# An audio tower on one core: the expert combine cut into twelve groups, six row buffers, and three setup edits

## The chip, the core and the metric

The kernel runs on one core of a Trainium2 chip. The metric is the device time of one execution in microseconds (us); of several runs the median is given. TensorE does the matrix products, VectorE, ScalarE and GpSimd the rest, and SyncE (SP) issues most of the DMAs. In the rows PE is TensorE, DVE is VectorE, ACT is ScalarE, POOL is GpSimd.

## The reference, cut to what matters

```python
h = tok(x, W, b)                         # two-way moving average, projection: (4, 750, 256)
h = h + attn0(layernorm(h), Wq, Wk, Wv)  # one head, rotary, causal
u = layernorm(h)
# dense path: 16 causal heads, then a gated unit with 1024 hidden
hd  = u + rmsnorm(heads(u) @ wo) * attn_norm_w
ffn = silu(hd @ w1) * (hd @ w3) @ w2
dense = hd + rmsnorm(ffn) * ff_norm_w
# sparse path: the best 2 of 8 experts per row
topw, topi = top_k(softmax(u @ router_w), 2)
eo = (silu(u @ ew1[e]) * (u @ ew3[e])) @ ew2[e]
sparse = rmsnorm(sum_k topw[k] * eo[topi[k]]) * moe_norm_w
h = h + dense + sparse
h = h + windowed_heads(layernorm(h)) @ Wout   # 16 rotary heads, 128 keys back
h = h + quantised_mlp(layernorm(h))           # rounded weights and activations, gelu
```

There are 3000 rows (4 batches of 750) of 256 columns, kept in fast memory as 24 tiles of 125 rows. Products that need fp32 accuracy are made as three products of high and low halves (split3).

## The kernel before

Stages follow each other, each in one or two blocks; a block gives every engine its own instruction list and ends in a barrier over all engines. In order: stage_tok_attn (letter a in tile names), stage_heads for the causal heads and the router (b), stage_ffn (c), stage_heads for the windowed heads (d), stage_quantised (e), and the store of the output. The edges between engines are semaphore counts written out by hand; each engine runs its list in order.

**stage_heads** (line 578) has a setup block, which loads and splits weights, and a main block. In the setup block (line 807) VectorE waits for all loads and scales the weights (line 853). In the main block the batches are pipelined by a list of steps with due times (class Trips). The first step is "norm": VectorE takes the statistics, GpSimd raises them to -1/2 (line 1173), VectorE writes six normalised tiles u (line 1247), and TensorE transposes them. After the first root GpSimd fills three constants (lines 1176 to 1180): zeros and ones in v_ext (125 x 1536 and 125 x 96), and three rows of ones in k_st (3 x 12000).

**stage_ffn** (line 1500) has one block of four parts.

1. Units 0 to 7 of the dense path. A unit is one quarter of the hidden width for 500 rows; six groups of 500 rows make 24 units. In unit n TensorE makes head(n) (up products) and tail(n-1) (down products); ScalarE makes silu and the high halves; VectorE gates the product (line 1904) and makes the low halves (line 1908). SP issues first the weights of the first quarter, then the rows hd, then the other quarters, two constants (half, ff_w, semaphore const_in), more rows and the eight experts' weights. ScalarE makes the weights' high halves (line 1751), VectorE their low halves (line 1898); VectorE's first instruction is preceded by a wait for const_in. The constants are used by finish(c), which scales 500 rows by their root and adds them to h (lines 1920, 1891); its root is GpSimd's (line 1850).
2. The expert loop over 54 tiles of 128 rows sorted by expert. Step j of TensorE is U(j+1), Dn(j-1), T2(j), T1(j+3): up products, down products, and two transposes. T1 (line 1685) turns the rows that SP loads (x_rows, line 1607) into one of four buffers. U first reads the expert's weight offset into a register. In SP's list x_rows(j+4) stands before out_rows(j), which stores the tile's output (line 1611) after ScalarE's copy:

```python
for j in range(SLOT_TILES):
    if j + 4 < SLOT_TILES:
        x_rows(j + 4)
    out_rows(j)
```

3. Units 8 to 23. In units 8 to 13 GpSimd issues 48 gathers (line 1867), eight per unit in its list, without a wait between them: for each of the 24 tiles the two expert outputs of each row. In units 15, 16, 17, 19, 20 and 21 one of six groups of four tiles is combined: VectorE mixes the two rows (lines 1930, 1933), ScalarE squares (line 1785), VectorE makes the variance, GpSimd the root (moe_root, line 1854), VectorE scales (line 1949) and adds to h (line 1891), each scaling linked to its add by a semaphore. All of it stands in VectorE's list behind the unit and ahead of the next one. In units 10, 14, 18 and 22 GpSimd's list has, behind that unit's gathers, the root of a dense group, and VectorE's list variance and finish.
4. A block of its own (give_back, line 91) in which GpSimd clears the stage's 53 semaphores.

The engine names of part 3 apply to both versions; only the numbers of groups and their units differ.

Of the kernel before, what the change touches and what calls it, by code (L numbers as in the profile page):

```python
# [70 lines left out]
class Memory:  # L71
# [100 lines left out]
def stage_tok_attn(nc, keep, io, h, ident, identb, scratch, cleared):  # L172

    with ExitStack() as stack:
# [37 lines left out]
        zeroed = m.sem("a_zeroed")  # L212
# [9 lines left out]
        load = m.sem("a_load")  # L222
        set_wT = m.sem("a_set_wT")
        set_hi = m.sem("a_set_hi")
        set_lo = m.sem("a_set_lo")
        set_scale = m.sem("a_set_scale")
        set_const = m.sem("a_set_const")
# [37 lines left out]
        block = stack.enter_context(nc.Block())  # L265
# [295 lines left out]
        keep.shared.close(c)  # L561

# [15 lines left out]
def stage_heads(nc, keep, io, h, ident, identb, local, routing=None, scratch=None):  # L578
# [9 lines left out]
    with ExitStack() as stack:  # L588
# [214 lines left out]
        with ExitStack() as inner:  # L803
# [3 lines left out]
            block = inner.enter_context(nc.Block())  # L807
# [55 lines left out]
            if not local:  # L863
                @block.gpsimd
                def _(pool):
# [6 lines left out]
        block = stack.enter_context(nc.Block())  # L872
# [623 lines left out]
GATHERS = 6  # L1496
MOE_AT = {15: 0, 16: 1, 17: 2, 19: 3, 20: 4, 21: 5}


def stage_ffn(nc, keep, io, h, ident, routing, scratch, cleared):  # L1500
    names = ("const_in made_hi made_lo moe_in up_mm down_mm silu gated g_hi "
             "g_lo sq ve rms_ok h_upd t1 xhi xlo U_mm s_silu s_mul t2 ghi glo D_mm ocp mixed m_sq m_ve m_rms "
             "scaled linked").split()
    with ExitStack() as stack:
        m = Memory(nc, stack, keep)
        s = {n: m.stage_sem(f"c_{n}") for n in names}
        for n, many in (("w_in", SL + E_N), ("hd_in", 2), ("x_in", 4), ("o_out", 4)):
            s[n] = [m.stage_sem(f"c_{n}{k}") for k in range(many)]
# [5 lines left out]
def ffn_program(nc, keep, io, h, ident, routing, scratch, cleared, s):  # L1514

    with ExitStack() as stack:
# [67 lines left out]
        def _(sp):  # L1584
# [19 lines left out]
            def x_rows(j):  # L1604
                if j >= 4:
                    sp.wait_ge(s["t1"], j - 3)
# [756 lines left out]
```

## Time and profile before

| | |
|---|---|
| median of 3 runs | 2019.85 us (2017.98 to 2026.34) |
| profiled execution, its own time | 2026.32 us |
| its span, first to last instruction | 2024.5 us |
| mean granted TensorE clock | 0.857 |
| busy: PE, DVE, ACT, POOL | 1484.2, 1161.9, 703.6, 311.4 us |
| feed-forward stage, first DMA issue to last update of h | 929.8 to 1407.3 us |
| of it the expert loop's transposes | 1021.0 to 1215.0 us |

The page's busy time is a share of the whole span. In the timeline a row with xN is a run of N instructions of one kind, its length is from the first one's start to the last one's end, and the brackets give the idle time of that engine before it and what ended it.

### The profile page before, as it was taken

The numbers are of one execution on the slowest core, as the hardware profiler recorded it, in microseconds if no ns is written. First come the engines' busy times: TensorE is split into PE (matmuls) and PEld (weight loads), VectorE is DVE, ScalarE is ACT, GpSimd is POOL, SyncE is SP. The second block draws the span as 40 slices with busy tenths as digits, with TensorE's granted clock in tenths as the row PEclk, the third lists the DMA queues.
The fourth block names the chain that finished last, engine by engine and source line by source line (L and its number), as shares of the span: only waits on it lengthen the run. The fifth ranks groups of instructions, "written<-read, shape, count | busy, mean of one in ns | idle before, by whom it ended". The sixth has DMA issues, their size and how long they took to land. (4 is left out here: it accounts for less than half of the span.)

```text
span 2024.5 us, 32403 instructions
## 1 busy us (share of the span) xinstructions
PE 1484.2 (73%) x10894; PEld 1159.3 (57%) x10894; DVE 1161.9 (57%) x2480; ACT 703.6 (35%) x1409; POOL 311.4 (15%) x222
## 2 busy tenths in 40 slices
PE   3578855989789788883978779585258988997353
PEld 2577744566466465542866668474246867785223
DVE  3666545766756767733633332275655766665774
ACT  0122221444444444442533332242022333343491
POOL 0111104112021023000000005600402010100111
PEclk8788876889889789895989999798677999899777
DMA  2000005234142152107112223300154152411001
GB/s 88 0 1 1 0 27 155 60 109 107 32 144 74 32 163 74 32 1 235 58 65 77 70 71 82 95 1 23 62 138 138 48 144 59 136 36 46 0 0 61
DMA packets 100032, 139.01 MB, mean 69 GB/s; under 512 B 30171, under 2 KB 88929, under 8 KB 99745
## 3 DMA queue, kind: packets, MB, share of 16 engines
q1 hardware_dynamic: 86433, 122.92, 20.8%
q0 software_dynamic: 12672, 13.45, 2.5%
q8 instruction: 93, 1.52, 0.3%
q10 hardware_dynamic: 768, 0.58, 0.1%
q14 instruction: 66, 0.54, 0.1%
HBM read 74.96 MB, written 61.27 MB: 67 GB/s over the span
## 5 line engine op out<-in xcount | busy, mean ns | idle before, releaser
L1143 ACT ACTIVATE b_probs<-b_ps 125x500 f32<-125x500 f32 (+1 forms) x352 | 187.4, 568 | 154.0 <-PE b_ps L1019 137.7
L1393 DVE TENSOR_REDUCE b_neg<-b_ps 125x1 f32<-125x500 f32 (+3 forms) x304 | 183.7, 645 | 77.8 <-PE b_ps L985 67.1
L979 PE MATMUL b_ps<-b_k_st,b_q_st 96*125 96x500 bf16 (+3 forms) x512 | 151.3, 340 | 48.9 <-DMA b_k_st<-scratch_stacks 21.9
L1143 ACT ACTIVATE d_probs<-d_ps 125x504 f32<-125x504 f32 (+1 forms) x176 | 100.5, 589 | 164.4 <-PE d_ps L1019 161.4
L1015 PE MATMUL b_ps<-b_q_st,b_k_st 99*125 99x500 bf16 (+3 forms) x512 | 147.9, 341 | 12.5 <-ACT b_probs L1143 10.2
L1393 DVE TENSOR_REDUCE d_neg<-d_ps 125x2 f32<-125x504 f32 (+2 forms) x176 | 116.7, 679 | 57.8 <-PE d_ps L982 50.8
L979 PEld LDWEIGHTS b_ps<-b_k_st,b_q_st 96*125 96x125 bf16 x512 | 74.3, 150 | 89.9 <-DVE b_neg L1393 30.1
L167 PE MATMUL c_ps<-c_hd,c_dw_hi 128*128 128x500 f32 x192 | 78.6, 410 | 64.2 <-DVE c_ag L1904 34.1
L979 PE MATMUL d_ps<-d_k_st,d_q_st 96*125 96x252 bf16 (+2 forms) x384 | 97.9, 289 | 33.7 <-DMA d_k_st<-scratch_stacks 29.8
L1015 PE MATMUL d_ps<-d_q_st,d_k_st 99*125 99x252 bf16 (+2 forms) x384 | 92.8, 278 | 16.0 <-ACT d_probs L1143 7.3
L1015 PEld LDWEIGHTS b_ps<-b_q_st,b_k_st 99*125 99x125 bf16 x512 | 69.2, 147 | 56.3 <-ACT b_probs L1143 39.0
L1038 PE MATMUL b_ps<-b_probs,b_v_ext 125*32 125x238 f32 (+6 forms) x1408 | 100.5, 401 | 0.2
L982 PE MATMUL d_ps<-d_mask_q,identb 125*125 125x252 bf16 (+2 forms) x384 | 95.0, 281 | 0.0
L167 PE MATMUL c_ps<-c_ew_hi,c_g_hi 128*128 x216 | 81.5, 377 | 17.1 <-issue 12.3
L1867 POOL DMA_INDIRECT c_rows<-scratch_slot_out,slot x48 | 59.9, 1248 | 218.7 <-DMA scratch_slot_out<-c_obufs 204.4
L1019 PE MATMUL d_ps<-d_mask_k,identb 125*125 125x252 bf16 (+2 forms) x384 | 90.6, 272 | 0.0
L979 PEld LDWEIGHTS d_ps<-d_k_st,d_q_st 96*125 96x125 bf16 x384 | 55.8, 148 | 48.6 <-DMA d_k_st<-scratch_stacks 30.1
L1019 PE MATMUL b_ps<-b_mask_k,identb 125*125 125x125 bf16 x384 | 82.6, 232 | 0.0
L167 PEld LDWEIGHTS c_ps<-c_hd,c_dw_hi 128*128 128x128 f32 x192 | 38.1, 198 | 73.3 <-DVE c_dw_lo L1898 30.5
L985 PE MATMUL b_ps<-b_mask_q,identb 125*125 125x125 bf16 x384 | 77.9, 236 | 0.0
L168 PE MATMUL c_ps<-c_hd,c_dw_hi 128*128 128x500 f32 x192 | 77.7, 405 | 0.0
L169 PE MATMUL c_ps<-c_hd,c_dw_lo 128*128 128x500 f32 x192 | 77.4, 403 | 0.0
(371 smaller groups left out, 4073.1 us busy)
## 6 DMA issues: line engine op xcount, KB each, us to landing
scratch_stacks<-b_part SPq DMA_DIRECT2D x48, 375.0 KB, 4.7
scratch_stacks<-d_part SPq DMA_DIRECT2D x48, 375.0 KB, 4.4
b_q_st<-scratch_stacks SPq DMA_DIRECT2D x16, 562.5 KB, 5.1
b_k_st<-scratch_stacks SPq DMA_DIRECT2D x16, 562.5 KB, 6.8
d_q_st<-scratch_stacks SPq DMA_DIRECT2D x16, 562.5 KB, 4.9
d_k_st<-scratch_stacks SPq DMA_DIRECT2D x16, 562.5 KB, 6.5
c_xrows<-scratch_slots SPq DMA_DIRECT2D x54, 128.0 KB, 2.0
c_ew_raw<-in_L_ffn_ew_dram SPq DMA_DIRECT2D x24, 256.0 KB, 6.5
```

The lines of the kernel that those rows point to most:

```text
L167: eng.matmul(out, lhs[0], rhs[0], start=first, stop=False)
L168: eng.matmul(out, lhs[0], rhs[1], start=False, stop=False)
L169: return eng.matmul(out, lhs[1], rhs[0], start=False, stop=last)
L979: mm = pe.matmul(out, q_st[0:STACK, hh, i * TT:(i + 1) * TT], k_st[0:STACK, hh, k0:k0 + n], start=True, stop=True)
L982: mm = pe.matmul(out, identb[:TT, :TT], mask_q[:, mc:mc + n], start=False, stop=True, skip_group_check=True)
L985: mm = pe.matmul(out[:, n - TT:n], identb[:TT, :TT], mask_q[:], start=False, stop=True, skip_group_check=True)
L1015: mm = pe.matmul(out, k_st[0:ROWS, hh, j * TT:(j + 1) * TT], q_st[0:ROWS, hh, q0:q0 + n], start=True, stop=True)
L1019: mm = pe.matmul(out[:, 0:w], identb[:TT, :TT], mask_k[:, 0:w], start=False, stop=True, skip_group_check=True)
L1038: mm = pe.matmul(ps[32 * e:32 * e + 32, 4 + bank, a0 - s0:a1 - s0], v_ext[:, j, g * HG + e, :], probs[:, (g * NT + j) % 2, e, a0 - q0:a1 - ...
L1143: act.activation(dst, second_out(x, unit), ACT.Exp).then_inc(c["exp"].sem, 1)
L1393: dve.tensor_reduce(dst, ps[:TT, bank, 0:per * n].rearrange("p (m n) -> p m n", n=n), AX_X, ALU.max, negate=True).then_inc(free_sem(t, p), 1)
L1867: pool.indirect_dma_start(rows[k][:, i], None, scratch["slot_out"], bass.IndirectOffsetOnAxis(ap=slot[:, k, i:i + 1], axis=0))\
```

## The change

Row buffers go from four to six (XB). The combine goes from six groups of four tiles to twelve of two (GT = 2), in units 10 to 21; gathers are issued three groups in unit 8 and one group in each of units 9 to 17, on six semaphores used twice. In moe_finish both tiles are scaled, then both added. The wait for const_in moves from VectorE's first instruction to the first finish. The three fills of stage_heads move from the main block to the setup block; there GpSimd also clears the semaphores of the stage before (seven of stage a in the first head stage, 55 of stage c in the second), and give_back is gone. Every block is made with no_gpsimd_drain=True.

```diff
-    def give_back(self, sems):
-        with self.nc.Block() as block:
-            @block.gpsimd
-            def _(pool):
-                for sem in sems:
-                    pool.sem_clear(sem)
...
-            if not local:
-                @block.gpsimd
-                def _(pool):
+            @block.gpsimd
+            def _(pool):
+                pool.memset(k_st[STACK:ROWS], 1.0).then_inc(set_const, 1)
+                pool.wait_ge(set_const, 1)
+                pool.memset(v_ext[:, :, :, HD:2 * HD], 0.0).then_inc(set_const, 1)
+                pool.wait_ge(set_const, 2)
+                pool.memset(v_ext[:, :, :, HD:HD + 1], 1.0).then_inc(set_const, 1)
+                for sem in used:
+                    pool.sem_clear(sem)
+                if not local:
                     pool.memset(ones[:], 1.0)
...
-        block = stack.enter_context(nc.Block())
+        block = stack.enter_context(nc.Block(no_gpsimd_drain=True))
...
-                    if isinstance(t, int) and t == -1:
-
-                        pool.memset(v_ext[:, :, :, HD:2 * HD], 0.0).then_inc(set_const, 1)
-                        pool.wait_ge(set_const, 1)
-                        pool.memset(v_ext[:, :, :, HD:HD + 1], 1.0).then_inc(set_const, 1)
-                        pool.wait_ge(set_const, 2)
-                        pool.memset(k_st[STACK:ROWS], 1.0).then_inc(set_const, 1)
-                        pool.wait_ge(set_const, 3)
...
-GATHERS = 6
-MOE_AT = {15: 0, 16: 1, 17: 2, 19: 3, 20: 4, 21: 5}
+GATHERS = 12
+GT = NTILES // GATHERS
+GOT = 6
+GATHER_AT = {8: range(0, 3), **{n: range(n - 6, n - 5) for n in range(9, 18)}}
+MOE_AT = {n: n - 10 for n in range(10, 22)}
+XB = 6
...
             def x_rows(j):
-                if j >= 4:
-                    sp.wait_ge(s["t1"], j - 3)
-                sp.dma_start(xrow[j % 4], scratch["slots"][bass.ds(row_of(j), P)]).then_inc(x_in[j % 4], 16)
+                if j >= XB:
+                    sp.wait_ge(s["t1"], j - XB + 1)
+                sp.dma_start(xrow[j % XB], scratch["slots"][bass.ds(row_of(j), P)]).then_inc(x_in[j % XB], 16)
...
-            for j in range(4):
+            for j in range(XB):
                 x_rows(j)
             hd_rows(2)
             hd_rows(3)
             for j in range(SLOT_TILES):
-                if j + 4 < SLOT_TILES:
-                    x_rows(j + 4)
+                if j + XB < SLOT_TILES:
+                    x_rows(j + XB)
                 out_rows(j)
...
             for n in range(PRE_UNITS, UNITS):
-                if n < PRE_UNITS + GATHERS:
-                    g = n - PRE_UNITS
-                    for i in range(g * CT, (g + 1) * CT):
+                for g in GATHER_AT.get(n, ()):
+                    for i in range(g * GT, (g + 1) * GT):
                         for k in range(2):
                             pool.indirect_dma_start(rows[k][:, i], None, scratch["slot_out"],
                                                     bass.IndirectOffsetOnAxis(ap=slot[:, k, i:i + 1], axis=0))\
-                                .then_inc(got[g], 16)
+                                .then_inc(got[g % GOT], 16)
                 if n % SL == 2 and n > PRE_UNITS + SL:
                     root(n // SL - 1)
                 if n in MOE_AT:
                     moe_root(MOE_AT[n])
...
             def finish(c):
                 dve.wait_ge(s["rms_ok"], c + 1)
+                if c == 0:
+                    dve.wait_ge(s["const_in"], 32)
...
             def mix(g):
-                dve.wait_ge(got[g], 16 * 2 * CT)
-                for i in range(g * CT, (g + 1) * CT):
+                dve.wait_ge(got[g % GOT], 16 * 2 * GT * (g // GOT + 1))
+                for i in range(g * GT, (g + 1) * GT):
...
-                for i in range(g * CT, (g + 1) * CT):
-                    link(dve.scalar_tensor_tensor(rows[1][:, i], rows[1][:, i], rms_m[:, g, i % CT:i % CT + 1], moe_w[:],
-                                                  ALU.mult, ALU.mult))
+                for i in range(g * GT, (g + 1) * GT):
+                    dve.scalar_tensor_tensor(rows[1][:, i], rows[1][:, i], rms_m[:, g, i % GT:i % GT + 1], moe_w[:],
+                                             ALU.mult, ALU.mult).then_inc(s["m_scaled"], 1)
+                for i in range(g * GT, (g + 1) * GT):
+                    dve.wait_ge(s["m_scaled"], i + 1)
                     add_to_h(i, rows[1][:, i])
...
-            dve.wait_ge(s["const_in"], 32)
             make(0)
             make(1)
```

## Rows read from the trace of the kernel before

**Rows 1.** Busy by window: length, each engine's time and count, clock, DMA

```profile
1038.00:1215.00 177.00, 140.14 (x774) 113.62 (x772) 59.39 (x146) 66.73 (x194) 0.00 (x0) 0.97 0.23 73
```

**Rows 2.** Waits from 1003 to 1250 us: total, times, longest

```profile
PE c_ps L1685 <- DMA c_xrows<-scratch_slots: 25.5, 25, 2.8
...
PE c_ps L167 <- issue: 12.3, 28, 0.7
```

**Rows 3.** Timeline of TensorE, expert loop: start, length, line, tiles [idle before]

```profile
1038.27 0.38 PE L1685 MATMUL c_ps<-ident,c_xrows 128*128 128x128 f32 x2
...
1100.77 0.44 PE L1685 MATMUL c_ps<-ident,c_xrows 128*128 128x128 f32 x2 [0.73 <-DMA c_xrows<-scratch_slots]
1101.61 0.49 PE L167 MATMUL c_ps<-c_ew_hi,c_g_hi 128*128 x1 [0.41 <-issue]
...
1104.24 0.49 PE L167 MATMUL c_ps<-c_ew_hi,c_g_hi 128*128 x1
...
1214.60 0.44 PE L1685 MATMUL c_ps<-ident,c_xrows 128*128 128x128 f32 x2 [2.74 <-DMA c_xrows<-scratch_slots]
```

**Rows 4.** Timeline of VectorE, one TensorE row among it, dense units 9 to 16

```profile
1241.14 1.27 DVE L1908 TENSOR_TENSOR c_g_lo<-c_ag,c_g_hi 128x500 fp32r<-128x500 f32 x2 [2.24 <-ACT c_g_hi L1768]
...
1249.41 1.27 DVE L1908 TENSOR_TENSOR c_g_lo<-c_ag,c_g_hi 128x500 fp32r<-128x500 f32 x2 [2.24 <-ACT c_g_hi L1768]
...
1308.65 1.67 DVE L1920 SCALAR_TENSOR_TENSOR c_ps<-c_ps,c_rms,c_ff_w 125x256 f32<-125x256 f32 x4 [24.84 <-POOL c_rms L1850]
...
1311.55 1.25 DVE L1904 TENSOR_TENSOR c_ag<-c_ag,c_ps 128x500 f32<-128x500 f32 x2
1312.36 0.76 PE L167 MATMUL c_ps<-c_hd,c_dw_hi 128*128 128x500 f32 x1 [22.39 <-DVE c_ag L1904]
...
1314.09 0.35 DVE L1930 TENSOR_SCALAR c_rows<-c_rows,chosen 125x256 f32<-125x256 f32 x1
...
1319.18 0.48 DVE L1949 SCALAR_TENSOR_TENSOR c_rows<-c_rows,c_rms_m,c_moe_w 125x256 f32<-125x256 f32 x1 [1.12 <-POOL c_rms_m L1854]
...
1322.61 1.26 DVE L1904 TENSOR_TENSOR c_ag<-c_ag,c_ps 128x500 f32<-128x500 f32 x2
```

**Rows 5.** Timeline of GpSimd: first of 48 gathers, root after the last

```profile
1233.32 1.62 POOL L1867 DMA_INDIRECT c_rows<-scratch_slot_out,slot  x1 [204.39 <-DMA scratch_slot_out<-c_obufs]
...
1307.57 1.04 POOL L1850 TENSOR_TENSOR c_rms<-c_rms,c_half 125x4 f32<-125x4 f32 x1
```

**Rows 6.** Timeline at the feed-forward stage's start, three engines

```profile
940.01 1.57 ACT L1751 ACTIVATE c_dw_hi<-c_dw_raw 128x1024 fp32r<-128x1024 f32 x2 [3.75 <-DMA c_dw_raw<-in_L_ffn_w_dram]
...
946.75 3.57 DVE L1898 TENSOR_TENSOR c_dw_lo<-c_dw_raw,c_dw_hi 128x1024 fp32r<-128x1024 f32 x4 [21.44 <-DMA c_ff_w<-in_L_ffn_ff_norm_w_dram]
...
948.03 0.79 PE L167 MATMUL c_ps<-c_hd,c_dw_hi 128*128 128x500 f32 x1 [30.07 <-DVE c_dw_lo L1898]
```

**Rows 7.** Timeline at the first head stage's start, VectorE and GpSimd

```profile
292.37 1.63 DVE L853 TENSOR_SCALAR b_o<-b_pv_sb 128x256 f32<-128x256 f32 x6 [9.70 <-DMA b_norm_w<-n_L_ffn_attn_norm_w_dram]
...
301.23 12.94 DVE L1247 TENSOR_SCALAR b_u<-h,b_mv,b_rstd 125x256 f32<-125x256 f32 x6 [2.15 <-POOL b_rstd L1173]
...
302.93 10.13 POOL L1180 MEMSET b_k_st<- 3x12000 bf16 x1
```

**Rows 8.** Timeline, feed-forward stage to second head stage, VectorE and SP

```profile
1405.91 1.40 DVE L1891 TENSOR_TENSOR h<-h,c_ps 125x256 f32<-125x256 f32 x4
1411.78 1.44 SPq L814 DMA_DIRECT2D d_pv_sb<-in_L_attn_Wqkv_dram  x3
...
1424.98 2.06 DVE L1236 BATCH_NORM_STATS2 d_stats<-h 125x6 f32<-125x256 f32 x6 [0.30 <-PEq L803]
```

**Rows 9.** One row load on SP's timeline; all in the page's part 6

```profile
1098.81 0.34 SPq L1607 DMA_DIRECT2D c_xrows<-scratch_slots  x1
...
c_xrows<-scratch_slots SPq DMA_DIRECT2D x54, 128.0 KB, 2.0
```

**Rows 10.** GpSimd's groups, 330 to 926 us: busy, mean ns, idle before

```profile
L1200 POOL DMA_INDIRECT scratch_slots<-b_u,b_slot_now x48 | 57.6, 1199 | 18.8 <-issue 18.8
```

More of the change, by code:

```diff
@@ L561, in stage_tok_attn @@
         keep.shared.close(c)
+        return [zeroed, load, set_wT, set_hi, set_lo, set_scale, set_const]
 H, HD = 16, 16
@@ L575, with stage_heads @@
 WINDOW = 128
-def stage_heads(nc, keep, io, h, ident, identb, local, routing=None, scratch=None):
+def stage_heads(nc, keep, io, h, ident, identb, local, routing=None, scratch=None, used=()):
     L = "d" if local else "b"
@@ L1495, with stage_ffn @@
 PRE_UNITS = PRE * SL
-GATHERS = 6
-MOE_AT = {15: 0, 16: 1, 17: 2, 19: 3, 20: 4, 21: 5}
-def stage_ffn(nc, keep, io, h, ident, routing, scratch, cleared):
+GATHERS = 12
[4 more added lines that the diff above has]
+XB = 6
+def stage_ffn(nc, keep, sems, io, h, ident, routing, scratch, cleared):
     names = ("const_in made_hi made_lo moe_in up_mm down_mm silu gated g_hi "
              "g_lo sq ve rms_ok h_upd t1 xhi xlo U_mm s_silu s_mul t2 ghi glo D_mm ocp mixed m_sq m_ve m_rms "
[L1503 to L1508, printed above, removed]
-        s["got"] = [m.sem(f"c_got{k}") for k in range(GATHERS)]
-        ffn_program(nc, keep, io, h, ident, routing, scratch, cleared, s)
-        m.give_back([s[n] for n in names] + s["w_in"] + s["hd_in"] + s["x_in"] + s["o_out"])
+             "scaled m_scaled").split()
+    m = Memory(nc, sems, keep)
+    s = {n: m.stage_sem(f"c_{n}") for n in names}
+    for n, many in (("w_in", SL + E_N), ("hd_in", 2), ("x_in", XB), ("o_out", 4)):
+        s[n] = [m.stage_sem(f"c_{n}{k}") for k in range(many)]
+    s["got"] = [keep.sem(f"c_got{k}") for k in range(GOT)]
+    ffn_program(nc, keep, io, h, ident, routing, scratch, cleared, s)
+    return [s[n] for n in names] + s["w_in"] + s["hd_in"] + s["x_in"] + s["o_out"]
 def ffn_program(nc, keep, io, h, ident, routing, scratch, cleared, s):
@@ L1552, in ffn_program @@
         w_in, hd_in, x_in, o_out, got = (s[n] for n in ("w_in", "hd_in", "x_in", "o_out", "got"))
-        xrow = [xrows[:, k] for k in range(4)]
+        xrow = [xrows[:, k] for k in range(XB)]
         obuf = [obufs[:, 0], obufs[:, 1], ag[:, 0, D:2 * D], ag[:, 1, D:2 * D]]
@@ L2280, in audio_tower @@
         stored = keep.sem("stored")
-        with nc.Block() as block:
+        with nc.Block(no_gpsimd_drain=True) as block:
             @block.gpsimd
@@ L2298, in audio_tower @@
         cleared = keep.sem("cleared")
-        stage_tok_attn(nc, keep, io, h, ident, identb, scratch, cleared)
-        stage_heads(nc, keep, io, h, ident, identb, False, routing, scratch)
-        stage_ffn(nc, keep, io, h, ident, routing, scratch, cleared)
-        stage_heads(nc, keep, io, h, ident, identb, True, None, scratch)
+        with ExitStack() as sems:
+            used = stage_tok_attn(nc, keep, sems, io, h, ident, identb, scratch, cleared)
+            stage_heads(nc, keep, io, h, ident, identb, False, routing, scratch, used)
+        with ExitStack() as sems:
+            used = stage_ffn(nc, keep, sems, io, h, ident, routing, scratch, cleared)
+            stage_heads(nc, keep, io, h, ident, identb, True, None, scratch, used)
         stage_quantised(nc, keep, io, h, ident)
-        with nc.Block() as block:
+        with nc.Block(no_gpsimd_drain=True) as block:
             @block.sync
```

51 lines of the change are left out of this document (23 added, 28 removed).

## The prediction

> **What bounds the kernel now.** I read the page's slices first, then busy time by window, then waits and the timeline of each stage's seams. Nothing global bounds it: six stages follow one another with barriers between, so every stall on the engine that paces a stage goes into the span. The diff touches four places, and each has a stall that the trace shows.
>
> The expert loop is the largest. From 1038 to 1215 us TensorE is busy 140 of 177 us at nearly full clock [rows 1]. The reader should see in the waits that 25 of its loop steps wait for a row load (25.5 us) and that 12.3 us more is TensorE's own "issue" time [rows 2]; the timeline shows why they come together: a transpose held 0.73 us by the load is followed by 0.41 us before the next weight product, while a step without a held transpose runs straight on [rows 3].
>
> The dense units after it go at 8.27 us each while no combine runs (1249.41 - 1241.14) [rows 4], which is TensorE's work. Then VectorE stands 24.84 us for GpSimd's root, and TensorE 22.39 us behind VectorE [rows 4]: GpSimd is issuing 48 gathers from 1233.32, and the root comes behind the last at 1307.57 [rows 5]. After that a unit with a four-tile combine takes 11.06 us (1322.61 - 1311.55) [rows 4].
>
> At the feed-forward stage's start VectorE's first instruction waits 21.44 us, ended by the norm weights' DMA, and TensorE starts at 948.03 [rows 6]. At the start of both head stages six normalisations take 12.94 us beside GpSimd's 10.13 us fill [rows 7]. And 4.5 us lie between the feed-forward's last update (1405.91 + 1.40) and the next stage's first DMA (1411.78) [rows 8].
>
> **Part A, six row buffers.** Now x_rows(j+4) is issued in step j, behind the store of an earlier tile on SP, and used at the end of step j+1. The issue at 1098.81 plus 2.0 us to landing [rows 9] gives 1100.8, and the transpose runs at 1100.77 [rows 3]: the load is late by the stall's 0.73 us. With six buffers the same issue serves a transpose two steps later. SP still sends it behind the same store, so its hour does not move, but two steps are 5 us of slack against 0.7 us (and against the longest wait, 2.8 us [rows 2]). So the waits go. What is late next is TensorE's own work: a step without a held transpose, from product to product, is 1104.24 - 1101.61 = 2.63 us [rows 3]. The transposes of tile 5 (1038.27) and of tile 53, the last (1214.60), are 48 steps apart [rows 3]: 176.3 us, 3.67 each. I take 2.70 (0.07 for issue time that does not vanish wholly): 48 x 2.70 = 129.6, a gain of 46.7 us. Bounds: only the recorded load waits go, 25.5 us [rows 2]; or every step takes 2.63, 50 us. I take the value near the upper end because it is a measured step. The two extra loads at the start stand ahead of hd_rows(2) on SP, which nothing needs until unit 8.
>
> **Part B, twelve combines of two tiles in units 10 to 21.** The stall at unit 14 goes: 22.4 us of TensorE. The six slow units go: 6 x (11.06 - 8.27) = 16.7 us. What replaces them: a unit's VectorE work is 2.54 us (1314.09 - 1311.55) plus the combine, now 8.52 us for four tiles (1322.61 - 1314.09) [rows 4]. The root's round trip of 1.12 us does not shrink, nor does the last square's (0.8 us, an estimate: 5.09 us from 1314.09 to 1319.18, less that trip and four mixes of 0.8, which are a 0.35 and a 0.48 run close); the rest halves: 3.3 + 1.9 = 5.2. So 7.75 us a unit, under TensorE's 8.27: nine of the twelve combines are hidden wholly, and the adds in two rows instead of linked one by one cost nothing.
>
> Three are not. In unit 10 GpSimd's first combine root stands behind 12 + 4 + 4 = 20 gathers. One gather takes (1307.57 - 1233.32)/48 = 1.547 us [rows 5], so the root begins at 1264.3 and ends at 1265.3; VectorE has unit 10 done at 1250.7 [rows 4] and with 1.6 for two mixes, 0.8 and 1.1 would have the root's result at 1254.1. That is a new wait of 11.2 us; behind it on VectorE stands unit 11's gating, and TensorE waits for that. In later units GpSimd's four gathers and a root are 6.2 + 1.0 = 7.2 us, inside 8.27. Units 14 and 18 carry a dense finish too (1.3 for variance and root, 2.9 from 1308.65 to 1311.55 [rows 4]): 7.75 + 4.2 = 11.95, over by 3.7 each, and in unit 14 the dense root stands behind four gathers, about 1.1 more: 8.5 us. The other unit with a finish, 22, has no combine. After long idle TensorE restarts at half clock (0.76 us for the first product at 1312.36 against 0.49 in the loop [rows 3, 4]); one such restart goes and two or three come: 2 us. Part B: 22.4 + 16.7 - 11.2 - 8.5 - 2 = 17.4 us. Bounds: 5 (every combine leaks 1 us) and 27 (the unit 14 and 18 overruns are absorbed).
>
> **Part C, constants awaited at their reader.** VectorE's first split needs only the first weights. ScalarE's high half of the second weights began at 940.01 [rows 6], and the first hidden rows stand ahead of those weights on SP, so they had landed by then; the low half for the first product can be ready by 937. TensorE can start between 937 and 940.0 instead of 948.03. I take 939.5: 8.5 us (8.0 to 11). Next late are the following weights, which land every 3 us against 8 us of work per unit. The wait itself moves to the first finish, long after the DMA.
>
> **Part D, fills moved to setup.** VectorE's six normalisations took 12.94 us; six scalings of the same size take 1.63 [rows 7]. So 11.3 us go, twice, and TensorE has nothing else there. In setup the 10.13 us fill starts with the block. In the first stage the weight loads release VectorE at 292.37 after a wait of 9.70 us [rows 7]; the block begins some 0.6 us into that wait, so the fill ends 1.0 us after 292.37 and would hold VectorE's scalings as it held the normalisations: 1.0 us, plus up to 1.7 for the two other fills. First stage: 11.3 - 2.5 = 8.8. In the second stage GpSimd also clears 55 semaphores in setup. The old clearing block cost the 4.47 us of [rows 8] less an ordinary seam of 0.6 (an estimate: twice the 0.30 that stands before 1424.98): 3.9 for 53 clears, 0.073 each, so 4.0 for 55. GpSimd then ends 10.2 + 1.9 + 4.0 = 16.1 us after the block's start; VectorE's first row of the next block now comes 13.2 after it (1424.98 - 1411.78) [rows 8]. That loses 2.9: 11.3 - 2.9 = 8.4. Together 17.2 (10, if VectorE is held throughout GpSimd's setup, to 22, if not at all).
>
> The Trainium skill, "SBUF — State Buffer", section "Who interferes with whom", says that a VectorE operation in a two-port mode and a GpSimd operation exclude each other, whichever began first, for the whole instruction. The 12.94 us agree with it, and by it VectorE is held in setup as priced; without it Part D would be 19.7.
>
> **Part E, no clearing block:** 3.9 us. **Part F, blocks without GpSimd's drain:** a seam of setup and main block has one now and is 0.30 us whole [rows 8], so ten give at most 3; I take 0.5, as the barrier stays.
>
> Sum: 46.7 + 17.4 + 8.5 + 17.2 + 3.9 + 0.5 = 94 us. The rows are of an execution of 2026.32 us (span 2024.5), 0.3% above the median of 2019.85. I take the gain from the median: 2019.85 - 94 = 1926.
>
> **Rivals.** *TensorE's issue becomes the loop's bound.* For it: 12.3 us of issue time, and no two free steps in a row are shown, so a free step may profit from the stall before it. Against: in a free step the product follows the transpose by 0.2 us [rows 3]. At 3.0 us a step Part A is 14 less: 1940.
>
> *The extra buffers change nothing,* because the load's hour is set by the store ahead of it on SP and not by a buffer. For it: issue comes 1.1 us after a store. Against: the load serves a tile two steps later. Part A gone: 1973.
>
> *Gathers and combines collide (the slower side).* Now the gathers run beside plain units; in the change they run beside mixes on VectorE. If VectorE's instructions keep GpSimd from issuing, 20 gathers grow in unit 10 and four in each of seven units. At g us per gather the extra is 20(g - 1.55) + 7(4g + 1 - 8.27); the 94 us are lost at g = 3.66, and beyond that the kernel is slower; at 4.0 the extra is 110 us, 2036. Against: the 48 scatters of the first head stage, issued beside its attention, hold GpSimd 1.2 us each [rows 10]. The Trainium skill, same page, section "A bandwidth-pool intuition that's wrong", says that a GpSimd-issued DMA cannot get its descriptors written while VectorE holds the shared port, and gives about 620 ns alone and 3100 beside a copy; by an estimate with 3.1 us for a gather a gain of 27 would be left, 1993 us. The trace of before shows no gather beside such a mix.
>
> **Chances.** Forecast 0.62 (1910 to 1945 around 1926), issue bound 0.18 (1935 to 1952), buffers without effect 0.07, collision short of a loss 0.03 and beyond it 0.025, and 0.075 for a better case (Parts B and D near their upper bounds: 1900 to 1910). The range 1903 to 1966 leaves out the buffers' rival, the collision and part of the better case. About 0.5%, 10 us, is what can be told from no change: faster 0.96, same 0.015, slower 0.025.
>
> **What would show it.** Right: no load among TensorE's waits in the loop, steps of 2.6 to 2.8 us; one VectorE wait of about 11 us for the combine's root in unit 10 and none of 25; TensorE's first feed-forward product no later than ScalarE's high half of the second weights, where it is now 8 us behind it; normalisations of 2 us and setup blocks 2 to 3 us longer. Wrong: row loads still before the transposes, units 11 to 21 over 9 us, or the held time appearing whole in setup.

## The result and the profile after

The changed kernel takes 1933.6 us (median of 4 runs, 1929.77 to 1938.43) against 2023.09 us: a ratio of 0.9556, 95% interval 0.9531 to 0.9582, so 4.2 to 4.7% faster. The forecast was 1926, with a range of 1903 to 1966. In a later set of runs the same kernel took 1924.99 us against 2016.9 (0.9537, 0.9513 to 0.9562). The profiled execution took 1929.8 us, its span is 1928.0; before, the span was 2024.5, so 96.5 us lie between the two traces.

Each part of the change sits in its own stretch of the span, so the difference can be told apart without running anything: take the same two events in both traces and subtract. The last column is the same measure in a kernel with that one edit undone (the experiments below).

| part of the prediction | predicted, us | between the two traces | edit undone |
|---|---|---|---|
| A, six row buffers: tile 5's transpose to tile 53's, and on to unit 8 | 46.7 | 52.0 + 1.9 | 47.4 + 2.1 |
| B, combines: first low half of unit 8 to the stage's last add | 17.4 | 12.7 | 11.6 |
| C, constants: stage's first DMA to TensorE's first product | 8.5 | 8.6 | 9.5 |
| D, fills: both head stages, first DMA to the first low half of the transposed rows | 17.2 | 15.5 | 15.7 |
| E, no clearing block | 3.9 | 3.9 | not run alone |
| F, no drain | 0.5 | not seen | not seen |
| sum | 94 | 94.6 | |

The other 1.9 us are in stretches that no edit touches: the main parts of the two head stages, from that low half to the next stage's first DMA, differ by -2.1 and +5.0 us, the first stage by -0.9, and so on. Such stretches vary between executions by as much as this (the first stage ended between 279.7 and 286.1 us over the profiles taken), which is why a term of 4 us can be read from a trace but not from a median.

**The expert loop.** One row of the busy-by-window view (columns as in [rows 1]), from tile 5's transpose to tile 53's:

```profile
1025.68:1150.02 124.34, 124.34 (x771) 109.69 (x770) 56.34 (x144) 63.61 (x193) 0.00 (x0) 1.00 0.31 101
```

TensorE is busy for the whole 124.34 us, at full clock; in [rows 1] it was 140 of 177. 48 steps take 2.59 us each instead of 3.67. The waits from 1003 to 1250 us (total, times, longest) have no row for the row loads any more, and of the 28 waits of TensorE put down to "issue" (time in which the engine waited for nothing that the profile shows) one of 0.6 us is left [rows 2]:

```profile
PE c_ps L160 <- DVE c_ag L1892: 16.6, 3, 10.5
DVE c_rows L1939 <- POOL c_rms_m L1850: 15.6, 6, 11.4
...
PE c_ps L160 <- issue: 0.6, 1, 0.6
```

TensorE's timeline in the loop: in all 49 steps from tile 5 on the product follows its transpose by 0.14 to 0.32 us, as the free step of [rows 3] did by 0.21.

```profile
1025.68 0.38 PE L1681 MATMUL c_ps<-ident,c_xrows 128*128 128x128 f32 x2
...
1098.26 0.38 PE L1681 MATMUL c_ps<-ident,c_xrows 128*128 128x128 f32 x2
1098.47 0.50 PE L160 MATMUL c_ps<-c_ew_hi,c_g_hi 128*128 x1
...
1150.02 0.38 PE L1681 MATMUL c_ps<-ident,c_xrows 128*128 128x128 f32 x2
```

The recorded waits of before (25.5 and 12.3 us) do not add up to the 52.0 us gained. Its step up to the product at 1101.61 [rows 3] began with the product at 1097.47 and took 4.14 us, 1.51 more than the free step, of which the profile gives 1.14 us as idle; the rest stands as busy time, which fell from 140.1 to 124.3 us. So the step from start to start prices a loop, not the list of waits.

**The combine.** GpSimd's timeline, first and 20th gather and the first combine's root (start, length, line, tiles, idle before):

```profile
1166.75 1.68 POOL L1862 DMA_INDIRECT c_rows<-scratch_slot_out,slot  x1 [150.69 <-DMA scratch_slot_out<-c_obufs]
...
1196.63 1.21 POOL L1862 DMA_INDIRECT c_rows<-scratch_slot_out,slot  x1 [0.30 <-issue]
1197.87 0.73 POOL L1850 TENSOR_TENSOR c_rms_m<-c_rms_m,c_half 125x2 f32<-125x2 f32 x1
```

VectorE's timeline, units 10 to 13, the low halves and the first scaled row of the first combine:

```profile
1182.91 1.27 DVE L1896 TENSOR_TENSOR c_g_lo<-c_ag,c_g_hi 128x500 fp32r<-128x500 f32 x2 [2.24 <-ACT c_g_hi L1764]
...
1198.63 0.88 DVE L1939 SCALAR_TENSOR_TENSOR c_rows<-c_rows,c_rms_m,c_moe_w 125x256 f32<-125x256 f32 x2 [11.44 <-POOL c_rms_m L1850]
...
1201.45 1.27 DVE L1896 TENSOR_TENSOR c_g_lo<-c_ag,c_g_hi 128x500 fp32r<-128x500 f32 x2
...
1212.62 1.27 DVE L1896 TENSOR_TENSOR c_g_lo<-c_ag,c_g_hi 128x500 fp32r<-128x500 f32 x2 [2.24 <-ACT c_g_hi L1764]
...
1220.88 1.27 DVE L1896 TENSOR_TENSOR c_g_lo<-c_ag,c_g_hi 128x500 fp32r<-128x500 f32 x2 [1.11 <-ACT c_g_hi L1764]
```

TensorE's first products of units 11, 15 and 19:

```profile
1200.91 0.76 PE L160 MATMUL c_ps<-c_hd,c_dw_hi 128*128 128x500 f32 x1 [10.48 <-DVE c_ag L1892]
...
1241.12 0.76 PE L160 MATMUL c_ps<-c_hd,c_dw_hi 128*128 128x500 f32 x1 [4.48 <-DVE c_ag L1892]
...
1280.59 0.46 PE L160 MATMUL c_ps<-c_hd,c_dw_hi 128*128 128x500 f32 x1 [3.34 <-DVE c_ag L1892]
```

The low half (line 1896) begins once a unit, so its starts give the unit lengths. From unit 8 to 23 the sixteen of them (1165.98 to 1316.17) give 8.26 or 8.27 us for units 9, 12, 13, 16, 17 and 20 to 22, 8.66 for unit 8, and 18.54, 11.17, 12.52, 11.53, 11.40 and 10.27 for units 10, 11, 14, 15, 18 and 19: 25.8 us over 8.27. The wait of 11.44 us is the root behind 20 gathers. Units 11, 15 and 19 have no long wait of their own; the clock column (third from the right) shows what they have. Busy by window, unit 11's beginning and its rest, and the beginnings of units 15 and 19:

```profile
1201.00:1205.00 4.00, 4.00 (x10) 3.24 (x11) 3.25 (x8) 2.02 (x6) 3.39 (x3) 0.50 0.32 73
1205.00:1212.50 7.50, 7.50 (x44) 6.68 (x43) 3.29 (x7) 1.71 (x4) 6.30 (x6) 0.91 0.29 71
...
1241.00:1246.00 5.00, 4.88 (x12) 3.96 (x13) 3.93 (x8) 2.23 (x6) 4.33 (x4) 0.50 0.31 66
...
1280.00:1285.00 5.00, 4.41 (x13) 3.59 (x14) 3.96 (x9) 2.23 (x6) 0.21 (x1) 0.66 0.01 3
```

After 10.48 us of idle TensorE runs at the lower level (0.50, 1.2 of 2.4 GHz) until about 1206; a product then takes 0.42 us from start to start instead of 0.23. Units 15 and 19 begin so behind 4.48 and 3.34 us of idle, unit 19 from its fourth product on.

**The stage's start and the head stages' starts.** SP, ScalarE, VectorE and TensorE at the feed-forward stage's start, to be read against [rows 6]:

```profile
925.03 0.92 SPq L1585 DMA_DIRECT2D c_dw_raw<-in_L_ffn_w_dram  x2
...
930.54 1.58 ACT L1747 ACTIVATE c_dw_hi<-c_dw_raw 128x1024 fp32r<-128x1024 f32 x2 [10.70 <-DMA c_dw_raw<-in_L_ffn_w_dram]
...
931.63 1.83 DVE L1886 TENSOR_TENSOR c_dw_lo<-c_dw_raw,c_dw_hi 128x1024 fp32r<-128x1024 f32 x2 [11.26 <-ACT c_dw_hi L1747]
...
934.69 0.76 PE L160 MATMUL c_ps<-c_hd,c_dw_hi 128*128 128x500 f32 x1 [21.57 <-DMA c_hd<-scratch_hdT]
```

GpSimd and VectorE at the first head stage's start, against [rows 7]:

```profile
284.23 10.09 POOL L859 MEMSET b_k_st<- 3x12000 bf16 x1 [44.72 <-POOLq L167]
...
292.49 4.83 DVE L847 TENSOR_SCALAR b_o<-b_pv_sb 128x256 f32<-128x256 f32 x6 [8.94 <-DMA b_norm_w<-n_L_ffn_attn_norm_w_dram]
...
304.62 2.03 DVE L1240 TENSOR_SCALAR b_u<-h,b_mv,b_rstd 125x256 f32<-125x256 f32 x6 [2.15 <-POOL b_rstd L1174]
```

VectorE and SP from the feed-forward stage's last add to the second head stage, against [rows 8]:

```profile
1326.74 1.40 DVE L1879 TENSOR_TENSOR h<-h,c_ps 125x256 f32<-125x256 f32 x4
...
1328.70 1.44 SPq L808 DMA_DIRECT2D d_pv_sb<-in_L_attn_Wqkv_dram  x3
...
1337.84 3.60 DVE L847 TENSOR_SCALAR d_o<-d_pv_sb 128x256 f32<-128x256 f32 x6 [9.70 <-DMA d_sin<-in_sin_heads_dram]
...
1344.41 2.06 DVE L1229 BATCH_NORM_STATS2 d_stats<-h 125x6 f32<-125x256 f32 x6 [1.17 <-PEq L797]
```

The first product comes 9.66 us after the stage's first DMA instead of 18.22, and it is the hidden rows' landing that ends TensorE's wait. The normalisations take 2.03 us; the scalings pay part of it (4.83 and 3.60 us instead of 1.63), so the setup blocks, from their first DMA to VectorE's first row of the main block, are 15.44 and 15.71 us long instead of 12.99 and 13.20. The seam is 0.56 us (1326.74 + 1.40 to 1328.70) instead of 4.47.

### The profile page after: what moved, and what is told of

Its sections match the earlier page's. It is cut to its first block and busy times, and to the rows that moved or that the text cites. A ratio compares the mean times of both kernels' runs of the same rounds, so it can differ in the third digit from the quotient of the medians.

```text
span 1928.0 us, 32445 instructions
## 1 busy us (share of the span) xinstructions
PE 1462.8 (76%) x10894; PEld 1152.6 (60%) x10894; DVE 1143.8 (59%) x2486; ACT 700.3 (36%) x1409; POOL 316.4 (16%) x228
## 3 DMA queue, kind: packets, MB, share of 16 engines
q8 instruction: 93, 1.52, 0.3%
## 5 line engine op out<-in xcount | busy, mean ns | idle before, releaser
L1020 PE MATMUL d_ps<-d_mask_k,identb 125*125 125x252 bf16 (+2 forms) x384 | 89.5, 270 | 0.0
L1862 POOL DMA_INDIRECT c_rows<-scratch_slot_out,slot x48 | 62.3, 1298 | 164.4 <-DMA scratch_slot_out<-c_obufs 150.7
L161 PE MATMUL c_ps<-c_ew_lo,c_g_hi 128*128 x216 | 73.8, 342 | 0.0
```

The lines of the kernel that those rows point to most:

```text
L161: eng.matmul(out, lhs[0], rhs[1], start=False, stop=False)
L1020: mm = pe.matmul(out[:, 0:w], identb[:TT, :TT], mask_k[:, 0:w], start=False, stop=True, skip_group_check=True)
L1862: pool.indirect_dma_start(rows[k][:, i], None, scratch["slot_out"], bass.IndirectOffsetOnAxis(ap=slot[:, k, i:i + 1], axis=0))\
```

## The experiments

Three sets of four kernels, each set on one chip. A time is the ratio of its runs to the runs of before in the same set, with the 95% interval; the changed kernel's own ratios are 0.9556 and 0.9537. First the five kernels that undo one part each.

**u_four**

```diff
-XB = 6
+XB = 4
```

> The changed kernel with four row buffers instead of six. Theory (the loads were late by less than a step, and two more buffers give each load a step more): the row loads come back among TensorE's waits in the expert loop (about 25 waits, 25 us), the step between the transposes of tiles 5 and 53 goes from 2.59 back to about 3.67 us, and the kernel from 1933.6 to about 1985 us (48 x 1.08 = 52 us). Rival (the load's hour is set by the store ahead of it, and the faster loop came from elsewhere): steps stay at 2.6 us and the time within 5 us of 1934.

Measured: 1970.76 us, 0.9766 (0.9723 to 0.9810). TensorE's waits from tile 5's transpose to tile 53's:

```profile
PE c_ps L1681 <- DMA c_xrows<-scratch_slots: 20.7, 24, 2.1
PE c_ps L160 <- issue: 10.9, 25, 0.6
```

Two of its steps on the timeline:

```profile
1103.01 0.44 PE L1681 MATMUL c_ps<-ident,c_xrows 128*128 128x128 f32 x2 [0.69 <-DMA c_xrows<-scratch_slots]
1103.86 0.49 PE L160 MATMUL c_ps<-c_ew_hi,c_g_hi 128*128 x1 [0.41 <-issue]
...
1106.28 0.38 PE L1681 MATMUL c_ps<-ident,c_xrows 128*128 128x128 f32 x2
```

The waits and the issue time are back together, in every other step. The loop takes 171.69 us, 3.58 a step. That is 4.6 us less than before's loop, and the longest load wait is 2.1 us against 2.8; what makes this difference is not shown. The rival (the loop is faster for another reason) falls: the buffers alone give 47.4 us in the loop and 2.1 behind it.

**u_const**

```diff
-                if c == 0:
-                    dve.wait_ge(s["const_in"], 32)
...
+            dve.wait_ge(s["const_in"], 32)
             make(0)
             make(1)
```

> The changed kernel with VectorE's wait for the two constants put back ahead of its first weight split. Theory: TensorE's first feed-forward product comes 18 us after the stage's first DMA instead of 9.7, everything behind it moves, and the kernel takes about 1942 us (+8.5). Rival (the hidden rows, whose landing ends TensorE's wait in the changed kernel, or the later weights set the pace, so that the start is made up by the end of the second chunk): +2 us or less, and the expert loop's first transpose less than 2 us later.

Measured: 1938.21 us, 0.9613 (0.9583 to 0.9644). TensorE's first product, 19.14 us after the stage's first DMA (918.27):

```profile
937.41 0.78 PE L160 MATMUL c_ps<-c_hd,c_dw_hi 128*128 128x500 f32 x1 [30.14 <-DVE c_dw_lo L1886]
```

In the kernels that keep this part of the change it comes 8.3 to 9.7 us after. From the first product to the first expert transpose all of them need 72.6 to 73.4 us, this one 72.9: nothing is made up later, and the rival falls.

**u_fills**

```diff
-                pool.memset(k_st[STACK:ROWS], 1.0).then_inc(set_const, 1)
...
                     pool.tensor_tensor(rstd[:], rstd[:], half[:], ALU.pow).then_inc(c["rstd"].sem, 1)
+                    if isinstance(t, int) and t == -1:
...
+                        pool.memset(k_st[STACK:ROWS], 1.0).then_inc(set_const, 1)
```

> The changed kernel with GpSimd's three fills put back behind the first root of the main blocks; the clears stay in the setup. Theory (a fill of 10.1 us holds the six normalisations, two fills cost twice): normalisations of 13 us again, setup blocks 2.5 us shorter each (the clears of 4 us lie beside the loads), so 2 x (10.2 - 2.5) = +15.5 us, about 1949 us. Rival (the hold is only carried from the normalisations to the scalings): +3 us or less.

Measured: 1938.91 us, 0.9613 (0.9578 to 0.9648). VectorE at the first head stage's start:

```profile
292.10 1.64 DVE L847 TENSOR_SCALAR b_o<-b_pv_sb 128x256 f32<-128x256 f32 x6 [9.80 <-DMA b_norm_w<-n_L_ffn_attn_norm_w_dram]
...
301.04 12.94 DVE L1242 TENSOR_SCALAR b_u<-h,b_mv,b_rstd 125x256 f32<-125x256 f32 x6 [2.15 <-POOL b_rstd L1169]
```

Setup blocks of 13.10 and 13.23 us, and 17.8 and 17.1 us from there to the first low half of the transposed rows instead of 7.6 and 6.9: 15.7 us more in the two stages together. The hold moves with the fill, and three quarters of it stay out of the way in setup.

**u_combine**

```diff
-GATHERS = 12
+GATHERS = 6
-GATHER_AT = {8: range(0, 3), **{n: range(n - 6, n - 5) for n in range(9, 18)}}
-MOE_AT = {n: n - 10 for n in range(10, 22)}
+GATHER_AT = {n: range(n - 8, n - 7) for n in range(8, 14)}
+MOE_AT = {15: 0, 16: 1, 17: 2, 19: 3, 20: 4, 21: 5}
```

> The changed kernel with six combines of four tiles in units 15 to 21 and eight gathers in each of units 8 to 13, as before; the adds stay in two rows. Theory: VectorE waits 25 us for the root in unit 14, the six units take 11 us each, units 9 to 13 run at 8.27 us, and the kernel takes about 1946 us (+12.7). Rival (gathers beside mixes, and the three clock restarts of the new deal, cost as much as the stalls they remove): within 5 us of 1934 or below it.

Measured: 1933.02 us, 0.9588 (0.9557 to 0.9619): by the time alone this is not told from the changed kernel. By the trace, units 8 to 23 and the finish take 173.71 us instead of 162.16. VectorE in units 14 and 15:

```profile
1237.23 1.67 DVE L1910 SCALAR_TENSOR_TENSOR c_ps<-c_ps,c_rms,c_ff_w 125x256 f32<-125x256 f32 x4 [24.84 <-POOL c_rms L1846]
...
1247.76 1.67 DVE L1939 SCALAR_TENSOR_TENSOR c_rows<-c_rows,c_rms_m,c_moe_w 125x256 f32<-125x256 f32 x4 [1.12 <-POOL c_rms_m L1850]
```

The wait of 24.84 us is back to the hundredth; five of the six units take 10.57 us rather than 11.06 (unit 15 takes 10.86). The adds in two rows are the one edit left in these units, so they account for it; unit 22 takes 1.6 us of it back (10.21 us, 8.61 before). So Part B is worth 11.6 us: of the 39.1 us that it removes (22.4 and 16.7 in the prediction), the 25.8 us of its own long units take back two thirds.

**u_drain** (the same in all seven blocks)

```diff
-        block = stack.enter_context(nc.Block(no_gpsimd_drain=True))
+        block = stack.enter_context(nc.Block())
```

> The changed kernel with GpSimd's drain left in every block. Theory (the barrier stays, so the drain is covered): +0.5 us, at most +3 us (ten seams at 0.3), and the seams as they are: 0.6 us between the feed-forward stage and the second head stage, 4 us between the first head stage and the feed-forward stage. Rival (the drains make up the 5 us by which the second head stage's main part, from its first transposed row to the next stage's first DMA, is shorter in every changed kernel so far, 413.9 to 415.3 us, than before, 420.3): +5 us, and that part 419 us or more.

Measured: 1925.74 us, 0.9541 (0.9504 to 0.9578), no difference to the changed kernel; the seams are 0.50 us to the second head stage and 2.87 us, from SP's last store to the first DMA, to the feed-forward stage (4.06 in the changed kernel), so no seam is longer with the drain. The second head stage's main part took 417.65 us: between the 413.9 to 415.3 us of the kernels without drains and the 419 us that the rival asked for.

Then three kernels that go further than the change.

**even**

```diff
-GATHER_AT = {8: range(0, 3), **{n: range(n - 6, n - 5) for n in range(9, 18)}}
+GATHER_AT = {n: range(n - 8, n - 7) for n in range(8, 20)}
```

> The changed kernel with one group of four gathers per unit from unit 8 to 19 instead of three groups in unit 8. Theory (unit 10's root waits only because 20 gathers stand ahead of it; with 12 ahead of it GpSimd is free at 1185 us on the changed kernel's clock, before VectorE asks at 1187): no wait of 11 us, unit 10 at 8.3 instead of 18.5 us, unit 11 at 8.3 instead of 11.2 (no clock restart), kernel 13 us less, about 1920 us. Rival 1 (the gathers now stand ahead of the dense root in unit 18 too, and lie beside three more mixes): 3 us of it are lost again in units 18 and 19, 1923 us. Rival 2 (the landing of the gathers, 4.2 us, becomes the bound): VectorE waits for row DMAs before its mixes, 1930 us or more.

Measured: 1912.49 us, 0.9477 (0.9441 to 0.9514). VectorE in units 10 and 11, and 18 and 19:

```profile
1177.87 1.27 DVE L1896 TENSOR_TENSOR c_g_lo<-c_ag,c_g_hi 128x500 fp32r<-128x500 f32 x2 [2.24 <-ACT c_g_hi L1764]
...
1182.69 0.88 DVE L1939 SCALAR_TENSOR_TENSOR c_rows<-c_rows,c_rms_m,c_moe_w 125x256 f32<-125x256 f32 x2 [0.85 <-POOL c_rms_m L1850]
...
1186.14 1.30 DVE L1896 TENSOR_TENSOR c_g_lo<-c_ag,c_g_hi 128x500 fp32r<-128x500 f32 x2 [0.74 <-ACT c_g_hi L1764]
...
1194.40 1.27 DVE L1896 TENSOR_TENSOR c_g_lo<-c_ag,c_g_hi 128x500 fp32r<-128x500 f32 x2 [1.09 <-ACT c_g_hi L1764]
...
1255.03 1.67 DVE L1910 SCALAR_TENSOR_TENSOR c_ps<-c_ps,c_rms,c_ff_w 125x256 f32<-125x256 f32 x4 [2.23 <-POOL c_rms L1846]
```

Units 10 and 11 take 8.27 and 8.26 us: with the wait (0.85 us left of 11.44) the 2.9 us of unit 11 go too, though nothing was done to unit 11. That is the restart's price, shown by taking its idle time away. The first rival's part came as well: the dense root of unit 18 stands behind gathers (2.23 us instead of 1.12), and units 18 and 19 take 12.50 and 11.51 us instead of 11.40 and 10.27.

**skip**

```diff
-GATHER_AT = {8: range(0, 3), **{n: range(n - 6, n - 5) for n in range(9, 18)}}
-MOE_AT = {n: n - 10 for n in range(10, 22)}
+GATHER_AT = {8: (0, 1), 10: (2,), 11: (3,), 12: (4,), 13: (5,), 15: (6,), 16: (7,), 17: (8,), 19: (9,), 20: (10,), 21: (11,)}
+MOE_AT = {9: 0, 10: 1, 11: 2, 12: 3, 13: 4, 15: 5, 16: 6, 17: 7, 19: 8, 20: 9, 21: 10, 23: 11}
```

> The changed kernel with the gathers dealt one group per unit, and the twelve combines in units 9 to 13, 15 to 17, 19 to 21 and 23, so that no unit has a combine beside a dense finish. Theory (the excess over 8.27 us in units 10, 11, 14, 15, 18 and 19 is 25.8 us, all of it VectorE's double load or the clock restart behind it): every unit at 8.3 us, the last combine lies in VectorE's wait of 6.4 us behind the last unit, and the kernel takes about 1908 us. Rival (the first combine, put in unit 9, waits for gathers that were issued one unit before, and the last one delays the last finish): a wait of 3 to 5 us in unit 9 and 5 us more at the end, about 1916 us.

Measured: 1901.33 us, 0.9417 (0.9378 to 0.9457). Busy by window, units 11 to 22:

```profile
1190.00:1286.00 96.00, 95.27 (x559) 84.65 (x557) 65.97 (x150) 39.79 (x106) 50.12 (x44) 1.00 0.21 57
```

VectorE's timeline at the end of unit 23:

```profile
1290.41 0.88 DVE L1939 SCALAR_TENSOR_TENSOR c_rows<-c_rows,c_rms_m,c_moe_w 125x256 f32<-125x256 f32 x2 [0.81 <-POOL c_rms_m L1850]
...
1292.50 0.17 DVE L1901 TENSOR_SCALAR c_rms<-c_ss 125x4 f32<-125x4 f32 x1 [0.54 <-ACT c_junk L1773]
```

TensorE is busy 95.27 of 96 us at full clock; every unit from 11 on takes 8.26 or 8.27 us (9 and 10 take 8.59 and 8.66). The combine in unit 23 fills a wait of 6.43 us down to 0.54. The stretch takes 135.83 us, 26.3 less than in the changed kernel, against 25.8 expected; the rival's waits are not there (unit 9 waits 1.76 us for its root and has room for it).

**fill_dve**

```diff
+                dve.memset(k_st[STACK:ROWS], 1.0).then_inc(set_const, 1)
...
                 dve.wait_ge(load, n_loads)
...
-                pool.memset(k_st[STACK:ROWS], 1.0).then_inc(set_const, 1)
```

> The changed kernel with the three fills of each setup block on VectorE, ahead of its wait for the loads, instead of on GpSimd. Theory (VectorE is idle for 9 us there, and the scalings of 4.83 and 3.60 us instead of 1.63 are held by GpSimd's fill): if VectorE fills 3 x 12000 in less than 9 us, the scalings take 1.63 us, the setup blocks 13 us each instead of 15.4 and 15.7, and the kernel 5 us less, about 1929 us. Rival (VectorE needs about GpSimd's 11.8 us for the three fills): the scalings begin 2.5 us later and are not held, setup blocks as now within 1 us, time unchanged.

Measured: 1924.53 us, 0.9536 (0.9500 to 0.9572), unchanged. VectorE in the first head stage's setup, whose first DMA goes out at 279.7:

```profile
282.25 10.06 DVE L838 MEMSET b_k_st<- 3x12000 bf16 x1 [3.24 <-issue]
292.69 1.34 DVE L839 MEMSET b_v_ext<- 125x1536 f32 x1 [0.38 <-issue]
```

VectorE needs as long for the fill as GpSimd, and begins it 2.6 us after the block's first DMA. The setups grow to 18.36 and 18.19 us, 5.4 more in all, more than the rival said; the times do not show it (in the profiled execution the first stage, which no edit touches, happened to be 4.5 us shorter than in the changed kernel's). Neither theory: the scalings are no longer held (the six take 1.52 us), but VectorE comes to them later than the fill on GpSimd would have let it.

The last set: the changed kernel **again** (no edit), and three more.

> The changed kernel once more, beside the other kernels of this call, as the measure of what a stage varies from execution to execution. Both theories: 1925 to 1938 us. For the second head stage's main part: theory (an effect of the change) 413 to 416 us; rival (the 420.3 us of the one trace of before was that execution's own): anything up to 420.

Measured: 1924.99 us, 0.9537 (0.9513 to 0.9562); second head stage's main part 415.0 us, in the range that the theory gave; the rival allowed it too.

**best** (the deal of skip, and one line more)

```diff
-                pool.memset(k_st[STACK:ROWS], 1.0).then_inc(set_const, 1)
+                pool.memset(k_st[STACK:ROWS].rearrange("p h t -> p (h t)").bitcast(F32), 1.00195693969726562).then_inc(set_const, 1)
```

> The kernel of label skip with the setup's large fill written as 3 x 6000 elements of four bytes (two bf16 ones each) instead of 3 x 12000 of two. Theory (GpSimd's fill time goes by elements, and the 2.5 us that each setup block lost against before is VectorE held by that fill, with the clears behind it in the second): the fill takes 5.1 us, the scalings 1.63 us in both stages, the setup blocks 13.0 and 13.2 us instead of 15.4 and 15.7, the kernel 5 us below skip (ratio to before 0.939). Rival (the fill goes by bytes, or the clears alone set the second block): fill 10 us and setups as in skip, or only the first stage gains, 2.4 us.

Measured: 1892.3 us, 0.9372 (0.9348 to 0.9396), 1.7% below the changed kernel of the same set. GpSimd's fill in the first head stage:

```profile
285.64 5.09 POOL L859 MEMSET b_k_st<- 3x6000 f32 x1 [44.73 <-POOLq L167]
```

VectorE's scalings in both head stages:

```profile
294.81 1.63 DVE L847 TENSOR_SCALAR b_o<-b_pv_sb 128x256 f32<-128x256 f32 x6 [9.85 <-DMA b_norm_w<-n_L_ffn_attn_norm_w_dram]
...
1306.77 1.63 DVE L847 TENSOR_SCALAR d_o<-d_pv_sb 128x256 f32<-128x256 f32 x6 [9.92 <-DMA d_sin<-in_sin_heads_dram]
```

The fill takes half the time and is over before the loads land; the setups are 13.15 and 13.16 us, as before the change, so the clears are covered too. From the trace of skip to this one the stretches of Part D shrink by 4.8 us (45.58 to 40.76), as expected. Its ratio is the lowest of all, though its interval overlaps that of skip (0.9378 to 0.9457).

**five**

```diff
-XB = 6
+XB = 5
```

> The changed kernel with five row buffers. Theory (the usual load is late by 0.7 us, and a fifth buffer gives a step, 2.6 us, of slack): steps of 2.60 to 2.65 us, at most a few load waits where a load takes 2.5 us longer, kernel within 3 us of the changed one. Rival (slack is needed for the bunched loads too, two of them behind each store): alternate steps still wait, loop between 135 and 170 us, kernel 10 to 45 us above the changed one.

Measured: 1922.96 us, 0.9535 (0.9504 to 0.9566). The loop, from tile 5 to tile 53:

```profile
1018.25:1142.98 124.73, 124.61 (x770) 109.75 (x769) 56.33 (x144) 63.60 (x193) 0.00 (x0) 1.00 0.32 101
```

2.60 us a step and no load wait: one buffer more than four is enough. The sixth gives nothing that these runs can tell.

**b_six** (the kernel before, six buffers)

```diff
-        xrows = m.sb("c_xrows", [P, 4, D], F32)
+        xrows = m.sb("c_xrows", [P, 6, D], F32)
...
-                if j >= 4:
-                    sp.wait_ge(s["t1"], j - 3)
+                if j >= 6:
+                    sp.wait_ge(s["t1"], j - 5)
```

> The kernel before with six row buffers and nothing else changed. Theory (the parts add up, each in its own stage): the loop of 48 steps takes 124 us instead of 176, the rest stays, the kernel takes 1967 us (2017 less 50). Rival (the stall at unit 14 and the late start take back part of it, because the gathers come earlier but the root does not): 1975 us or more.

Measured: 1967.3 us, 0.9733 (0.9694 to 0.9773), 49.6 us below before; the loop takes 124.32 us. The stall at unit 14 (30.46 us for that unit), the late start (18.89 us) and the clearing block (4.59 us) are as before: the parts add up, and more than half of the change's gain is one number.

## Why the prediction was right, step by step

**Part A** was right in its mechanism and a little small: 2.59 us a step, not 2.70. The 0.07 us set aside for issue time that stays was not needed, and the measured step is even below the free step of 2.63 that gave the upper bound. The end of the load waits was the sign named; that the issue time goes with them wholly is more than was forecast. That five buffers do as well agrees with the lateness of 0.73 us that the step was built on.

**Part B** is where the sum was off: 17.4 forecast, 12.7 found. The wait in unit 10 was right (11.2 predicted, 11.44 on VectorE, 10.48 on TensorE), so was the double load of units 14 and 18 (8.5 predicted, 4.25 + 3.13 found), and so are the nine combines taken as hidden: what units 11, 15 and 19 have over 8.27 us is not theirs. The term that failed is "one such restart goes and two or three come: 2 us". Units 11, 15 and 19 are 2.90, 3.26 and 2.00 us over 8.27, 8.2 us in all; from TensorE's first product of each to its first of the next unit the excess is 2.53, 2.89 and 1.63 us, 7.1 in all. By the prediction's own signs units of over 9 us speak against it; 14 and 18 it expected there, 11, 15 and 19 not. The prediction showed one slow product (0.76 us; the 0.49 beside it is a product of another kind) and did not work out its 2 us; some 8 to 14 products of each of these units run at the lower level, at 0.42 us from start to start instead of 0.23. Nor did the restart that goes give anything back: unit 15 of before, behind the 22.39 us of idle, took 11.09 us where units 16 and 17 took 11.06 and 11.07. even (unit 11) and skip (all three) show the cause: without the idle time these units take 8.26 or 8.27 us. The size varies: in the eight profiled kernels with this deal unit 11 took 10.29 to 11.17 us, unit 15 11.04 to 11.52, unit 19 10.25 to 10.28. Another 1.2 us is lost behind the last low half (11.97 us to the stage's last add, 10.75 before); why is not shown.

**Part C** was right to 0.1 us, and that is luck. The prediction let the weights' halves decide and took the hidden rows as landed; in the trace the low half is done at 933.46 (931.63 + 1.83), and TensorE waits until 934.69 for the hidden rows. In the other kernels that keep this edit the product comes 8.3 to 9.4 us after the first DMA, so the part is worth 9 to 10 us there.

**Part D**: setup blocks 2.45 and 2.51 us longer (2.5 and 2.9 predicted), normalisations 2.03 us. The gain per stage was set at 11.3 us; it is 10.2: the normalisations take 2.03 us and not the 1.63 of the scalings, and the low half behind them, whose high half used to be ready while they were held, now waits 0.6 us for it. best shows that the rest of the cost was the fill's length in setup. The Trainium skill, "VectorE: DVE Perf Modes", section "Zero memsets can be issued as uint32 (trn2)", says that a memset goes by elements whatever their type, and gives the trick for zeros on VectorE; here it holds for a value of ones on GpSimd (10.09 us for 12000 elements, 5.09 for 6000 of twice the size).

**Parts E and F** came as priced. E was read from the seam alone and not undone by itself; u_drain, with its drains back and a seam of 0.50 us, shows that the 3.9 us are not the drain's. F cannot be told from nothing.

**The sum.** That 94 us came so near the 94.6 us between the traces is in part luck: Part A with the stretch behind it was 7.2 us better than priced, Parts B and D were 4.7 and 1.7 us worse. The medians differ by 89.5 and, in the later set, 91.9 us.

**The rivals.** TensorE's issue as the loop's bound is refuted by the 0.6 us that are left of it. Buffers without effect: refuted by u_four and b_six. Gathers and combines hardly collide: the 48 gathers take 1298 ns on average, 1248 before. Only 8 of them overlap a mix; these take 1.41 us on average and 1.72 at most, the other 40 1.28 us, all far from the 3.66 us at which the kernel would have been slower. In even and skip 9 and 11 overlap one, at 1.38 and 1.35 us. The Trainium skill, "SBUF — State Buffer", section "A bandwidth-pool intuition that's wrong (but worth ruling out)", gives about 3100 ns for a GpSimd-issued DMA that overlaps a VectorE copy; no gather here comes near it, and beside these mixes the measurement decides.

**Open.** The second head stage's main part took 420.3, 417.4 and 417.65 us in the three profiled kernels with GpSimd's drain (before, b_six, u_drain) and 413.6 to 415.5 in the eleven without. The seams do not hold it, and u_drain's time is not longer. Whether it is chance was not settled.

## What to carry to other kernels

When a loop's transfers are late by less than a step, the price is not the lateness but what restarts behind it; one more buffer is the edit, and the next free step in the trace gives its value. When work is dealt over units, count per unit for the engine and for each in-order queue: a small operation whose result someone awaits must not stand behind a burst on the same engine, and no unit should get two extras while another has none. Price each idle time of TensorE of several us with the slow stretch that follows it, read from the clock column.

## What the runs showed of the hardware

After idle times of 10.48, 4.48 and 3.34 us TensorE's next products ran at the lower clock; the three units behind them were 8.2 us longer in all. Behind 22.39 us of idle in the kernel before, the unit took 11.09 us where the next two of its kind took 11.06 and 11.07: there VectorE had the longer work, and the lower clock cost next to nothing. The large fill costs the same on VectorE and GpSimd (10.06 and 10.09 us); on GpSimd it goes by elements, not bytes (5.09 us where the same bytes are written as 6000 elements). While the fill ran, VectorE's six normalisations took 12.94 us instead of 2.03. In the two setup blocks of fill_dve VectorE's first instruction began 2.6 us after the block's first DMA (282.25 against 279.68 in the first), where GpSimd's begins with it (284.23 against 284.22 in the changed kernel).
